# Softmax normalisation in a fused attention and int8 feed-forward kernel: eight 32-partition products from the reciprocals in place of DMA copies and one product

## The diff under test

VectorE multiplies `oo` by `rcp` straight away, in eight products of 32 partitions by 256 columns, each reading `rcp` at the partitions where that quarter's reciprocals lie. The tile `r`, its semaphore and the eight DMAs of each pair are gone; ScalarE's next logarithm into `rcp` waits for the product instead of the copies. The batch of an even pair comes 8 steps after the pair's first step instead of 6, that of an odd pair stays at 7; the normalisation comes 2 steps after the batch instead of 3. The ring `p` has nine buffers instead of eight.

```diff
--- before.py
+++ after.py
@@ -24,7 +24,7 @@
 SCALE = 0.125
 NE = 7
 CENTER = 32.0
-NPB = 8
+NPB = 9
 
 
 PAIR2 = 2
@@ -43,9 +43,9 @@
 SLOTS = 8
 
 
-PV_STEP = (6, 7)
+PV_STEP = (8, 7)
 PV_STEP_LAST = 6
-NORM_AFTER = 3
+NORM_AFTER = 2
 PER_BLOCK = STEPS * SLOTS
 
 
@@ -243,7 +243,6 @@
         ones_sb = sb("ones_sb", [128, 32], BF16)
         pbuf = [sb(f"p{i}", [128, 1024], BF16) for i in range(NPB)]
         ofm = [sb(f"ofm{i}", [128, 8 * 512], BF16) for i in range(2)]
-        rbuf = sb("r", [128, 512], F32)
         rcp = sb("rcp", [128, 256], F32)
         ubuf = [sb(f"u{i}", [128, 512], F32) for i in range(4)]
         small = sb("small", [128, 126], F32)
@@ -284,7 +283,7 @@
 
 
 
-        sem_names = ["SC", "DN", "DE", "PV", "EX", "MK", "EA", "EV", "LN", "RC", "RB", "NM", "Z", "XA", "BS", "MV", "AM", "SL", "QL",
+        sem_names = ["SC", "DN", "DE", "PV", "EX", "MK", "EA", "EV", "LN", "RC", "NM", "Z", "XA", "BS", "MV", "AM", "SL", "QL",
                      "PL", "GH", "GO", "GN", "GD", "GV", "GR", "GM", "GX", "QA", "QB", "QC", "XB", "AD",
                      "TN", "TQ0", "TQ1", "TL0", "TL1", "TL2", "TL3", "C", "CK", "CI", "CW", "CB", "XS2", "XS3", "WV0",
                      "WV1", "WO", "WQ", "ER0", "ER1", "FA", "FB"]
@@ -708,7 +707,7 @@
             def sums(t, p):
                 n = 8 * t + p
                 lane.wait_ge("DE", n + 1)
-                lane.wait_ge("RB", 128 * n)
+                lane.wait_ge("NM", n)
                 act.activation(out=rcp[:, :], in_=de[:, 0:256], func=AF.Ln).then_inc(sems["LN"], 1)
                 lane.wait_ge("LN", n + 1)
                 act.activation(out=rcp[:, :], in_=rcp[:, :], func=AF.Exp, scale=-1.0).then_inc(sems["RC"], 1)
@@ -800,12 +799,16 @@
 
             def normalise(t, p):
                 n = 8 * t + p
-                lane.wait_ge("RB", 128 * n + 128)
+                lane.wait_ge("RC", n + 1)
                 lane.wait_ge("PV", n + 1)
                 if p == 0 and t >= 2:
                     lane.wait_ge("DN", done("P", t - 2, 3, 1))
-                dve.tensor_tensor(out=ofm[t % 2][:, 512 * p:512 * (p + 1)], in0=oo[:, :], in1=rbuf[:, :], op=ALU.mult
-                                  ).then_inc(sems["NM"], 1)
+                for r0 in range(0, 128, 32):
+                    for q0 in (0, 256):
+                        s0 = 64 * (r0 // 64) + 32 * (q0 // 256)
+                        m = dve.tensor_tensor(out=ofm[t % 2][r0:r0 + 32, 512 * p + q0:512 * p + q0 + 256],
+                                              in0=oo[r0:r0 + 32, q0:q0 + 256], in1=rcp[s0:s0 + 32, :], op=ALU.mult)
+                m.then_inc(sems["NM"], 1)
 
             def mask(b):
                 t, _, j = tile_of(b)
@@ -1142,17 +1145,6 @@
                     lane.wait_ge("AD", 2 * (8 * t + 2 * tc + half) + 2)
                 sp.dma_start(out=outh[rows_of(t, tc), 512 * half:512 * half + 512], in_=u).then_inc(sems[f"ST{ui}"], 16)
 
-            def spread(t, p):
-                n = 8 * t + p
-                lane.wait_ge("RC", n + 1)
-                lane.wait_ge("NM", n)
-                for g in range(4):
-                    hp, q0 = g // 2, 256 * (g % 2)
-                    for d in range(2):
-                        r0 = 64 * hp + 32 * d
-                        sp.dma_start(out=rbuf[r0:r0 + 32, q0:q0 + 256], in_=rcp[32 * g:32 * g + 32, :]
-                                     ).then_inc(sems["RB"], 16)
-
             def load_frows(buf, variant):
                 sp.dma_start(out=qa[64:64 + NE, buf * 512:buf * 512 + 1024], in_=frowh[variant]).then_inc(sems["FA"], 16)
                 sp.dma_start(out=qb[0:NE, buf * 512:buf * 512 + 1024], in_=frowh[variant]).then_inc(sems["FB"], 16)
@@ -1174,8 +1166,6 @@
             before = None
             for (t, slot, i) in STEP:
                 at = (slot, i)
-                if number(t, slot, i) - 1 in pv_at:
-                    spread(*pv_at[number(t, slot, i) - 1])
                 if before in group_at and group_at[before][0] == "P":
                     store(*group_at[before][1:])
                 if (t, slot, i) in group_at:
```

## The program it belongs to

```python
xn = _layernorm(x)
# attention, bias-free, per head h, in blocks of 512 queries
q, k, v = split(einsum('bse,fe->bsf', xn, w_in), 3)
# keys of a block of queries: the block before and its own (1024), delta = qi - kj + win
valid = (delta >= 0) & (delta <= win)          # and no block before the first
scores = q @ k2 / sqrt(D) + slopes[h] * delta  # -inf where not valid
o = softmax(scores) @ v2
attn = einsum('bse,fe->bsf', o, w_out)
# feed-forward, int8
x_scale = maximum(max|xn| over a row, 1e-6) / 127
x_q = clip(round(xn / x_scale), -128, 127)
ffn = (x_q @ weight_q.T) * x_scale * weight_scale + bias
out = x + attn + ffn
```

## Baseline

| what | value |
|---|---|
| time, median of 3 | 1680.68 us (1680.21 to 1683.2) |
| time of the profiled execution | 1672.0 us |
| its span, slowest core | 1670.4 us |
| TensorE matmul busy | 1545.0 us (92%) |
| VectorE busy | 858.4 us (51%) |
| ScalarE busy | 936.4 us (56%) |
| GpSimd busy | 820.4 us (49%) |
| TensorE clock granted on that core, mean | 0.982 |
| copies `r` from `rcp` | 1024 DMAs of 32 KB, 1.9 us from issue to landing (median) |

### One profiled run, no edit

How to read it: one execution, slowest core, us unless ns; L and a number is a source line. 1 busy time by engine, 2 the same in 40 slices (tenths; PEclk the granted TensorE clock), 3 DMA queues, 4 the chain that set the end, 5 groups by cost and what they waited for, 6 DMA issues and landing times.

```text
span 1670.4 us, 39491 instructions; the slowest of 8 cores (1659.9 to 1670.4 us)
## 1 busy us (share of the span) xinstructions
PE 1545.0 (92%) x12844; PEld 718.5 (43%) x12844; DVE 858.4 (51%) x1592; ACT 936.4 (56%) x1998; POOL 820.4 (49%) x1234
## 2 busy tenths in 40 slices
PE   6658899999999999999999999999999899999998
PEld 3223344444443444444443444444444344444443
DVE  4423645646464454745646364564636446474363
ACT  5324666666643656666653566666664366666661
POOL 5314544546455454544556454544635545454263
PEclk9878999999999999999999999999999999999999
DMA  9866664654655455474555646465465645447443
GB/s 188 160 163 141 159 172 141 154 149 127 177 154 150 145 154 148 122 189 121 153 155 160 166 123 169 134 154 160 129 166 152 148 143 157 148 121 176 127 110 83
DMA packets 258048, 248.24 MB, mean 149 GB/s; under 512 B 156204, under 2 KB 189484, under 8 KB 257336
## 3 DMA queue, kind: packets, MB, share of 16 engines
q1 hardware_dynamic: 252664, 231.03, 50.1%
q0 software_dynamic: 5184, 14.68, 5.2%
HBM read 153.32 MB, written 37.75 MB: 114 GB/s over the span
## 4 chain that ended last, share of the span: by engine, by line
PE 52%; SPq 19%; DMA 7%; issue 7%; POOL 6%; DVE 5%; ACT 3%; DVEq 0%; POOLq 0%; ACTq 0%
PE dn L586 38%; SPq L1153 12%; DMA r<-rcp 6%; PE oo L628 4%; SPq L1116 3%; PE sc L536 3%; PE sc L551 3%; PE de L619 3%; ACT p L670 2%; SPq L1105 1%; DVE p L825 1%; POOL xqt L978 1%; SPq L1129 1%; POOL u L920 1%; SPq L1143 1%
## 5 line engine op out<-in xcount | busy, mean ns | idle before, releaser
L670 ACT ACTIVATE p<-sc,kbias_sb 128x256 bf16<-128x256 f32 (+3 forms) x1392 | 604.1, 520 | 409.5 <-PE sc L551 409.3
L586 PE MATMUL dn<-xnfm,wqk 128*128 128x512 bf16 x1920 | 449.6, 382 | 0.0
L920 POOL TENSOR_TENSOR u<-u,xres 128x256 f32<-128x256 f32 x240 | 170.1, 729 | 328.2 <-DVE u L799 328.1
L825 DVE TENSOR_TENSOR p<-p,tri_sb 128x512 bf16<-128x512 bf16 (+1 forms) x608 | 259.6, 432 | 101.3 <-ACT p L682 96.0
L586 PEld LDWEIGHTS dn<-xnfm,wqk 128*128 128x128 bf16 x1920 | 180.0, 98 | 227.8 <-issue 29.6
L586 PE MATMUL dn<-wq_sb,xqfm 128*128 128x512 bf16 x960 | 228.0, 380 | 31.6 <-DVE q L756 31.5
L586 PE MATMUL dn<-wout_sb,ofm 128*128 128x512 bf16 x1024 | 243.6, 382 | 3.9 <-DVE ofm L807 3.9
L586 PE MATMUL dn<-wv_sb,xnfm 128*128 128x512 bf16 x1024 | 243.9, 381 | 0.0
L628 PE MATMUL oo<-p,vst 128*32 128x512 bf16 (+3 forms) x3584 | 154.2, 305 | 30.7 <-DVE ofm L807 30.7
L807 DVE TENSOR_TENSOR ofm<-oo,r 128x512 bf16<-128x512 f32 x128 | 88.3, 690 | 183.3 <-DMA r<-rcp 183.1
L682 ACT ACTIVATE p<-sc 128x1024 bf16<-128x1024 f32 (+3 forms) x152 | 145.5, 960 | 54.5 <-PE sc L536 54.3
(11 more groups left out here) (81 smaller groups left out, 1409.9 us busy)
## 6 DMA issues: line engine op xcount, KB each, us to landing
wqk<-w2bf SPq DMA_DIRECT2D x224, 256.0 KB, 3.2
xres<-x SPq DMA_DIRECT2D x64, 512.0 KB, 4.6
r<-rcp SPq DMA_DIRECT2D x1024, 32.0 KB, 1.9
xpre<-x SPq DMA_DIRECT2D x62, 512.0 KB, 4.7
out<-u SPq DMA_DIRECT2D x124, 256.0 KB, 2.4
wqk<-w POOLq DMA_DIRECT2D x16, 256.0 KB, 8.7
w2bf<-wqk SPq DMA_DIRECT2D x16, 256.0 KB, 2.9
wq_sb<-w POOLq DMA_DIRECT2D x8, 256.0 KB, 11.3
```

Source lines behind the costliest of these rows:

```text
L586: m = pe.matmul(out=dn[g % 2][:, :], lhsT=lhs, rhs=rhs, start=(k == 0), stop=(k == 7))
L670: m = act.activation(out=pbuf[b % NPB][:, 512 * hp + c0:512 * hp + c1], in_=sc[b % 2][:, 512 * hp + c0:512 * hp + c1], func=AF.Exp, bias=k ...
L825: dve.tensor_tensor(out=pt, in0=pt, in1=m, op=ALU.mult).then_inc(sems["MK"], 1)
L920: pool.tensor_tensor(out=u[:, 256 * q:256 * q + 256], in0=u[:, 256 * q:256 * q + 256], in1=buf[:, 512 * half + 256 * q:512 * half + 256 * ...
```

## A guess before measuring

TensorE was taken to bound the kernel, idling in the middle only for VectorE. From 1680.7 us, 20 us back at the start and 16 us in the middle gave 1645 us, range 1612 to 1685.

## On the chip

New time over old: 1.0157, so slower.

The changed kernel takes 1706.88 us (1703.72 to 1708.31) against 1680.45 us for the kernel before on the same chip: a ratio of 1.0157, 95% interval 1.0131 to 1.0184. It is slower by 1.6%, where 1645 us had been forecast. The profiled execution took 1703.72 us, its span is 1702.1 us.

A forecast was written before the change was run, and what follows sets the result against it.

The forecast's parts named there:

- 20 us back at the start: First 200 us, where the copies were slow: half of TensorE's 40.7 us loss comes back, 20 us.
- What bounds the kernel: Long middle stretch: TensorE bounds the kernel, idling only in waits for VectorE, 56.3 us in 1400.
- A pair holds VectorE for 2.8 to 3.3 us, only 0.7 to 1.2 us longer than before: VectorE's normalisation: a pair's eight products take 2.8 to 3.3 us, against 2.1 us of copy wait and product before.
- The lower bound, half of 0.690 us: VectorE: a product of 256 columns takes at least half of 0.690 us, at most 0.418 us.
- The wait for the copies is time that VectorE gets back: VectorE before every normalisation: the wait for the reciprocals' DMA copies, 183.1 us over 128 pairs, goes.
- The normalisation comes one step earlier: VectorE's program order: a pair holds it one step earlier, at a time no longer dependent on the DMA queue.
- New waits of 40 us in the middle, 16 us back: Middle: Q's late copy costs TensorE about 1 us twice a block; new waits 40 us against 56.3, 16 us back.
- few other collisions: Middle: further TensorE waits besides Q's late copy, counted within the 40 us of new waits.
- waits for first data: Start: what the rest of the 40.7 us, beyond the 20 us regained, turns into.
- Nothing at the end: End of the kernel: the forecast sum has no term for it, only for start and middle.
- The even batch two steps later gives masks more time: Even pairs' batches: masks get more time, and with the ninth buffer this costs nothing.
- The way to a slower kernel: VectorE's 3.3 us batch delays dense-bank copies: 64 odd pairs pass on 1.2 us each, some 1717 us; slower given 0.20.

## Looking back

### Why the prediction was wrong

The prediction added 20 us back at the start and 16 us back in the middle, and came to 1645 us; measured were 1706.88 us. The step that failed is the one on the middle: it put the new waits of TensorE there at 40 us against some 56 before, and they came to 100.0 us. By the two profiled executions, with the program cut at the second pair of the second block and of the last block, the start gained 36.7 us, the middle 14 blocks lost 53.2 and the end lost 15.3.

The main cause: the change put eight products of 0.42 us, 3.45 us in one piece, into VectorE's program order at steps where a mask and a row maximum follow and then the copy of Q out of one of two dense banks. TensorE needs that bank two groups later and waits, 2.1 us at two places of every block and 0.5 to 1 us at three more. TensorE's waits in the middle 14 blocks rose from 57.8 to 100.0 us, and the time at the lower of the clock's two levels rose from 10.2 to 27.3 us. Halving the products' time alone (four products of 64 partitions for a pair, in a kernel that leaves out bringing each quarter to its own reciprocals) took these waits to 22.7 us and the kernel to 1584.59 us; keeping all eight and only spreading them and the layer norm's statistics over VectorE's steps took them to 38.2 us and the kernel to 1629.67 us. The first shows that the products' length costs the time, the second that it does so by being bunched ahead of copies and not by VectorE's total.

Point by point:

- *What bounds the kernel.* Right: TensorE, whose idle time in the middle is waits for VectorE. Over the eight kernels that were measured (before, changed and six variations), the middle less its waits and less half the time at the lower clock is 1333 to 1344 us, while the times go from 1585 to 1901 us.
- *A pair holds VectorE for 2.8 to 3.3 us, only 0.7 to 1.2 us longer than before.* Just outside: 3.45 us. Each product takes 0.419 us for a quarter of the partitions and half of the columns of one that takes 0.690 us; from these two, a column costs (690 - 419) / 256 = 1.06 ns and an instruction some 0.15 us however many columns it has (an estimate). The number of partitions saves nothing: at 256 columns a product of 64 takes 0.415 us and an addition over all 128 takes 0.418. The lower bound, half of 0.690 us, left the fixed part out. The Trainium skill, "VectorE: DVE Perf Modes", section "The TRN2 errata", gives (N + 151) / 0.96 ns for a float32 addition of two tensors of N columns. By that formula 256 columns take an estimated 0.424 us; the trace agrees within 0.005 us, with 0.419, though one operand of the product lies in PSUM.
- *The wait for the copies is time that VectorE gets back.* True for the sum only. The waits fell by 171 us (183.3 to 12.6) and the busy time rose by 355 us (858.4 to 1213.9), so the rest had to come out of VectorE's other idle time, and that lies elsewhere: its wait for the dense group of K even rose, from 146.8 to 211.8 us, while Q's copy came late. The comparison of 3.3 with 2.1 us for a pair was one of averages over all pairs, and the waits are made at a few steps.
- *The normalisation comes one step earlier.* True for odd pairs alone, 9 steps after the pair's first step instead of 10; an even pair's comes one step later, 10 instead of 9. It is the odd pairs' products that now stand between the copies of K and Q.
- *New waits of 40 us in the middle, 16 us back.* This is the term of the sum that failed: the waits came to 100.0 us and the middle lost 53.2 us. The place was right, a normalisation and the row maximum ahead of Q's copy twice a block, but the wait there is 2.1 us and not 1, and the "few other collisions" were three more places in every block (0.8 us at slot 1, step 1; 1.0 at slot 7, step 1; 0.5 at slot 5, step 2). The sum used the length of one hold; it should have added what VectorE does from the start of K's copy to the end of Q's, 6.35 us in one such place (copy, products, mask, row maximum, copy), and set it against TensorE's two groups and scores, which were done 4.35 us after the start of K's copy. The difference, 2.0 us, is about the 2.15 us that TensorE waited there.
- *The clock.* Not in the sum. The time at the lower level in the middle went from 10.2 to 27.3 us, some 9 us more lost; in the start it fell from 44.4 to 6.8 us, which gave back some 7 us of work at half speed. With the products at the old steps and eight buffers it was 146.8 us of the middle.
- *20 us back at the start.* The right mechanism, too small: 36.7 us. The long waits there, 13.1 us at most for a pair's copies, went almost wholly, and they did not turn into waits for first data: no wait of TensorE in the first 135 us is ended by a DMA, and the longest, 12.7 us for the first normalised rows, was 12.4 us before. With the products in the first block alone and all else as before, the start took 141.2 instead of 171.4 us and the kernel 1654.01 us.
- *Nothing at the end.* It lost 15.3 us: 11.0 of waits and the rest by the clock. The last even batch, two steps later, brings eight products ahead of a mask for which the last batch waits (3.1 us), and quantisation on VectorE stands between another pair's products and Q's copy (4.1 us).
- *The even batch two steps later gives masks more time.* Right, and worth far more than the prediction gave it: with the products at the old steps and with eight buffers the kernel took 1900.64 us, 194 us more than with the new steps and nine buffers; how the 194 us divide was not run.
- *The way to a slower kernel* that was named, VectorE's products holding up the copies out of the dense banks, is what happened. Its price of 1.2 us for every odd pair was near (2.1 us at two of four, 0.8 and 1.0 at the others), but it was given a chance of 0.2, since the forecast itself let the new waits of the middle stay under the old ones. That the 1717 us it named lie near 1706.88 is in part luck: it kept all the old waits of the middle and left out the clock and the end.

### What to carry to other kernels

Before a DMA rearrangement is replaced by small operations on an engine that works in order, price them as instructions, with their fixed part, and not as bytes. Then lay them into that engine's program between two copies that free a buffer, and add up everything that stands there: VectorE's busy share over the whole span, 51% before and 71% after, said nothing on the few steps where it was full. Some 1214 us of VectorE work gave 1706.88 us when it was bunched, and 1226 us of it gave 1629.67 us when it was spread out. Replaced in the first block alone, where they were slow, the copies gave 1654.01 us with nothing else moved; replaced everywhere they paid only with the work spread out.

### What the runs showed of the hardware

Consecutive products of which an operand starts on another partition than the one before did not overlap at all here. In the kernel before, the mask that follows the single product starts 83 ns before the product's end (median of the trace). Each of the eight products takes its part of `oo` or of `rcp` from another partition than the one in front, and starts 13 ns (median) after that one has ended; so a pair takes 3.45 us, where 8 x 0.419 with an overlap of 83 ns would be some 2.8 us (an estimate). The four products of 64 partitions change their first partition once: there the next one starts 13 or 14 ns after the end, and between two on the same partitions 70 to 81 ns before it. The set takes 1.52 us, 0.14 less than 4 x 0.415. The Trainium skill, "VectorE: DVE Perf Modes", section "Two Vector instructions with no wait between them", gives as a model that an instruction starts only when all earlier ones have finished if an operand of it starts in another group of 32 partitions than the last one read from, or written to, the same memory. The trace agrees: 13 ns after the end against 70 to 83 ns before it.

TensorE's clock fell behind single waits of some 2 us. In the changed kernel TensorE waits 1.98 us until 798.67 us, has done 0.33 us of work from 797 to 799, and is then granted half the clock while it works. The columns are the stretch, its length, the busy us of TensorE's matmuls, its weight loads, VectorE, ScalarE and GpSimd (with the number of instructions), the granted clock as a share of 2.4 GHz, the DMA engines' busy share and GB/s:

```profile
797.00:799.00 2.00, 0.33 (x2) 0.22 (x3) 1.97 (x4) 2.00 (x6) 1.85 (x4) 0.99 0.00 0
799.00:801.00 2.00, 2.00 (x6) 0.66 (x5) 1.69 (x5) 0.60 (x2) 2.00 (x4) 0.50 0.34 129
801.00:803.00 2.00, 1.78 (x7) 0.75 (x7) 1.81 (x4) 0.00 (x0) 2.00 (x4) 0.66 0.79 254
```

All eight stretches at the lower level in the middle of that kernel begin within 1.2 us after the end of a wait of 1.98 to 2.20 us for Q's copy. Most such waits did not bring the clock down: waits of 2.1 us on average recurred 26 times in 13 blocks.
